# Attention over sorted edges: one stream of 512-edge groups replaced by four streams, one per 32-partition quadrant

### What is the reference?

```python
q = (x @ Wq).reshape(n, H, DQK)                      # H = 8, DQK = DV = 16
x_e = x[src]                                         # "dst" of this layer's edge list is src
wk, wv = mlp2(edge_attr_64, k_...), mlp2(edge_attr_64, v_...)
k = tensor_product(x_e, edge_attr_9, wk, Cqk)        # sum over 9 harmonics, times wk
v = tensor_product(x_e, edge_attr_9, wv, Cv)
attn = einsum('ehd,ehd->eh', q[dst], k)
amax = segment_max(attn, dst)
ex = exp(attn - amax[dst])
denom = segment_sum(ex, dst)
upd = segment_sum(v * (ex / (denom[dst] + 1e-16))[..., None], dst) @ W_out
out = batch_norm(x @ W_self + upd)
```

### What was edited?

The padded edges are cut into four consecutive stretches of 202 tiles, and group g takes tile g of each (`by_group` reorders the inputs on the host). The scores of the four tiles go to four quadrants of 32 partitions, 128 columns wide, so the scans are 128 columns wide too. The shifted scores and the factors for carried columns are turned on TensorE, exponentials are taken from PSUM after the turn, and the values `vw` are transposed before they are weighted. The sums and denominators of g-1 stand ahead of the turn of the exponents of g in TensorE's queue. GpSimd scales four carried columns for a group, one for each stream. A new stage, `join_streams`, scales and joins the columns at the three borders and copies the four column ranges into one table for the next stage. The setup also makes a small table that marks the groups of each stream's first node.

```diff
@@ -1274,51 +1289,48 @@
                 act.wait_ge(z_ready, KC * g + c + 1)
                 nc.scalar.copy(z_hi[p][:, c, :], z[:, c % 2, :]).then_inc(high_sb, 1)
+            def exponentials(g, p):
+                act.wait_ge(et_ps, g + 1)
+                if not (is_first(g, 0) or is_first(g, 1)):
+                    act.wait_ge(added, STEPS * (g - 1))
+                nc.scalar.activation(et[p][:], b_attn[:, 0:P + TG], ACT.Exp).then_inc(et_sb, 1)
             def body(g, n, p, next, front, back):
                 q = 1 - p
+                old = not (is_first(g, 0) or is_first(g, 1))
                 if next:
                     high(g + 1, q, 0)
-                if not (is_first(g, 0) or is_first(g, 1)):
+                    high(g + 1, q, 1)
+                if old:
+                    empty_num(g - 2, p)
+                if next:
+                    high(g + 1, q, 2)
+                if old:
                     empty_den(p)
                 if next:
-                    high(g + 1, q, 1)
-                    high(g + 1, q, 2)
+                    high(g + 1, q, 3)
                     hidden(g + 1, q)
-                    high(g + 1, q, 3)
                 if front:
                     act.wait_ge(w_ps, g + 1)
                     if not is_first(g, 0):
                         act.wait_ge(vw_ready, g)
                     nc.scalar.activation(wk[:], b_wk_sum[:], ACT.Identity, bias=sb["L2_k_b2"][:, 0:1]).then_inc(w_sb, 1)
-                if front:
                     nc.scalar.activation(wv[:], b_wv_den[:], ACT.Identity, bias=sb["L2_v_b2"][:, 0:1]).then_inc(w_sb, 1)
-                if back:
-                    act.wait_ge(ex_sb, g)
-                    for t in range(TG):
-                        mine = slice(t * COLG, (t + 1) * COLG)
-                        nc.scalar.copy(ex_packed[mine, :], ex[q][mine, t * P:(t + 1) * P]).then_inc(packed, 1)
-                    act.wait_ge(vt_ps, g)
-                    nc.scalar.copy(vt[:], b_hid_vt[:].rearrange("p (t c) -> p t c", t=TG)).then_inc(vt_sb, 1)
-                    act.wait_ge(et_ps, g)
-                    nc.scalar.copy(et[:], b_wv_den[:, 0:TG * COLG].rearrange("p (t c) -> p t c", t=TG)).then_inc(et_sb, 1)
+                if has_two(g):
+                    take_rows(*in_two(g, n, p))
                 if front:
                     make_onehot(g, p)
-                if has_two(g):
-                    take_rows(*in_two(g, n, p))
-                if back:
-                    empty_num(g - 1, q)
-                if front:
-                    act.wait_ge(shifted, 2 * g + 2)
-                    nc.scalar.activation(ex[p][:], ex[p][:], ACT.Exp).then_inc(ex_sb, 1)
+                    exponentials(g, p)
                 if is_first(g, G):
+                    empty_num(G - 1, q)
                     empty_den(q)
             def first(g, n, p):
                 take_rows(g, n, p)
-                for c in range(3):
+                for c in range(KC - 1):
                     high(g, p, c)
                 hidden(g, p)
-                high(g, p, 3)
                 take_rows(*after(g, n, p))
             stage_idx(0, 0)
             def add(g, p):
                 bases = window_bases(nc, mybir.EngineType.Pool, sb, TG * g)
-                factor = ex[p][:, GE:GE + 1].unsqueeze(1).to_broadcast([P, 2, 1])
-                pool.wait_ge(ex_sb, g + 1)
+                pool.wait_ge(et_sb, g + 1)
                 pool.wait_ge(sum_sb, COPIES * (g + 1))
                 pool.wait_ge(low_ready, (KC - 1) * (min(g + 4, G) if isinstance(g, int) else g + 4))
+                pool.sem_inc(pool_go, 1)
                 if not is_first(g, 0):
                     pool.wait_ge(added, STEPS * g)
-                pool.sem_inc(pool_go, 1)
-                first_col = sb["acc_den"][:, :, bass.ds(bases[0], 1)]
-                pool.tensor_tensor(first_col, first_col, factor, ALU.mult).then_inc(added, 1)
+                    pool.sem_inc(pool_go, 1)
                 for t in range(TG):
-                    pool.wait_ge(added, STEPS * g + t + 1)
-                    if t == TG - 1:
-                        pool.wait_ge(topped, min(g + 3, G) if isinstance(g, int) else g + 3)
+                    first_col = sb["acc_den"][:, :, t:][:, :, bass.ds(bases[t], 1)]
+                    factor = et[p][:, P + t:P + t + 1].unsqueeze(1).to_broadcast([P, 2, 1])
+                    pool.tensor_tensor(first_col, first_col, factor, ALU.mult).then_inc(added, 1)
+                for t in range(TG):
+                    pool.wait_ge(added, STEPS * g + TG + t)
                     pool.sem_inc(pool_go, 1)
-                    window = sb["acc_den"][:, :, bass.ds(bases[t], P)]
+                    window = sb["acc_den"][:, :, t:][:, :, bass.ds(bases[t], P)]
                     pool.tensor_tensor(window, window, sums[p][:, :, t, :], ALU.add).then_inc(added, 1)
             pool.memset(sb["acc_den"][:], 0.0).then_inc(acc_clear, 1)
...
@@ -1407,8 +1419,10 @@
                 if not first:
                     sp.wait_ge(topped, g - 1)
                     sp.sem_inc(sp_go, 1)
-                sp.dma_start(mask[p][:, 0:GE], dram["dst_step"][bass.ds(g * GE, GE)].partition_broadcast(P)
-                             ).then_inc(mask_in[p], 16)
+                for t in range(TG):
+                    sp.dma_start(mask[p][t * COLG:(t + 1) * COLG, 0:P],
+                                 dram["dst_step"][bass.ds(g * GE + t * P, P)].partition_broadcast(COLG)
+                                 ).then_inc(mask_in[p], 16)
             for p in two:
                 load(p, 0, p, True)
@@ -1432,7 +1446,9 @@
                 if not is_first(g, 0):
                     pe.wait_ge(hid_sb, 2 * g)
                 if not (is_first(g, 0) or is_first(g, 1)):
-                    pe.wait_ge(shifted, 2 * (g - 1))
+                    pe.wait_ge(vx_ready, g - 1)
+                    pe.wait_ge(et_sb, g - 1)
+                    pe.sem_inc(pe_go, 1)
                 nc.tensor.matmul(b_hid_vt[:, 0:GE // 2], sb["L2_w1"][0:D, :], feat[p][0:D, :], start=True, stop=True)
                 nc.tensor.matmul(b_attn[:, 0:GE // 2], sb["L2_w1"][D:P, :], feat[p][D:P, :], start=True,
                                  stop=True).then_inc(hid_ps, 1)
@@ -1482,41 +1498,48 @@
                     nc.tensor.matmul(b_wv_den[:], sb["L2_w2"][D:P, :], hid[p][D:P, :], start=True,
                                      stop=True).then_inc(w_ps, 1)
                     last_part(g, p).then_inc(k_ps, 1)
+                if has_two(g):
+                    prepare(*in_two(g, n, p))
+                if front:
                     split_product(b_v, "L2_Cv", g, p, False).then_inc(v_ps, 1)
-                if back:
-                    pe.wait_ge(vx_ready, g)
-                    if next:
-                        pe.wait_ge(hid_sb, 2 * (g + 2) - 1)
-                    for t in range(TG):
-                        mm = nc.tensor.transpose(b_hid_vt[:, t * P:(t + 1) * P], vx[:, t * P:(t + 1) * P], sb["ident"][:])
-                    mm.then_inc(vt_ps, 1)
-                if front:
                     pe.wait_ge(u_ready, g + 1)
                     if next:
                         pe.wait_ge(hid_sb, 2 * (g + 2))
-                    nc.tensor.matmul(b_attn[:], sb["head_sum"][:], u[:], start=True, stop=True).then_inc(attn_ps, 1)
+                    else:
+                        pe.wait_ge(et_sb, g)
+                    for t in range(TG):
+                        mm = nc.tensor.matmul(b_attn[t * COLG:(t + 1) * COLG, 0:P], sb["head_sum"][:, 0:COLG],
+                                              u[:, t * P:(t + 1) * P], start=True, stop=True)
+                    mm.then_inc(attn_ps, 1)
+                    pe.wait_ge(vw_ready, g + 1)
+                    if not next:
+                        pe.wait_ge(vx_ready, g)
+                    for t in range(TG):
+                        mm = nc.tensor.transpose(b_hid_vt[:, t * P:(t + 1) * P], vw[p][:, t * P:(t + 1) * P],
+                                                 sb["ident"][:])
+                    mm.then_inc(vt_ps, 1)
+                if next:
+                    pick_q(*after(g, n, p))
                 if back:
                     if front:
                         pe.wait_ge(w_sb, 2 * (g + 1))
                     else:
                         pe.wait_ge(sum_sb, COPIES * (g - 1))
-                    pe.wait_ge(packed, TG * g)
-                    nc.tensor.transpose(b_wv_den[:, 0:P], ex_packed[:], sb["ident"][:]).then_inc(et_ps, 1)
-                if next:
-                    pick_q(*after(g, n, p))
-                if has_two(g):
-                    prepare(*in_two(g, n, p))
-                if back:
-                    pe.wait_ge(vt_sb, g)
+                    pe.wait_ge(vx_ready, g)
                     pe.wait_ge(onehot_ready, g)
                     for t in range(TG):
-                        nc.tensor.matmul(b_wk_sum[:, t * P:(t + 1) * P], vt[:, t, :], onehot[q][:, t, :],
```

(212 more changed lines are left out.)

47 lines of the change are left out of this document (26 added, 21 removed).

### What did one profiled run look like?

The page is one execution under the profiler, slowest core; times in us unless marked ns, Lnnn a source line. Parts: engine busy times, 40 slices in busy tenths (PEclk is TensorE's granted clock), DMA queues, the critical chain, the costliest instruction groups (busy, mean ns, idle before and its releaser), DMA issues. The chain is left out here.

```text
span 4749.0 us, 93479 instructions
## 1 busy us (share of the span) xinstructions
PE 4159.9 (88%) x21268; PEld 2933.5 (62%) x21268; DVE 3671.3 (77%) x7892; ACT 2762.9 (58%) x7136; POOL 2268.4 (48%) x2659
## 2 busy tenths in 40 slices
PE   4999879699999999999999999999987777777776
PEld 2444444566666666666666666666665666666665
DVE  8999755499999999999999999999973555555554
ACT  3888600288888888888888888888861100000000
POOL 2000000255555555555555555555531777777774
PEclk9999879699999999999999999999995555555555
DMA  2222145488877888778877878877751333333332
GB/s 87 108 85 105 81 187 215 109 174 171 174 171 171 172 170 173 171 172 172 172 171 170 173 174 173 173 170 172 171 113 31 78 76 76 77 76 76 78 76 47
DMA packets 576478, 639.81 MB, mean 135 GB/s; under 512 B 204472, under 2 KB 416248, under 8 KB 572482
## 3 DMA queue, kind: packets, MB, share of 16 engines
q1 hardware_dynamic: 517362, 554.10, 48.9%
q0 software_dynamic: 52288, 81.11, 8.7%
q10 hardware_dynamic: 6736, 3.53, 0.3%
HBM read 584.50 MB, written 53.94 MB: 134 GB/s over the span
## 5 line engine op out<-in xcount | busy, mean ns | idle before, releaser
L1337 POOL DMA_INDIRECT attn_rows<-x_twice,attn_idx x808 | 865.2, 1071 | 284.6 <-issue 261.8
L1717 POOL DMA_INDIRECT msg_rows<-a_rows,msg_idx x808 | 780.2, 966 | 366.8 <-issue 217.7
L1359 POOL TENSOR_TENSOR acc_den<-acc_den,attn_sums 128x256 f32 x808 | 552.3, 684 | 581.3 <-DVE attn_top L1603 442.9
L1756 PE MATMUL msg_at_dst<-msg_bwin,msg_pick 128*128 128x64 f32 x1616 | 397.6, 428 | 269.7 <-DVE msg_pick L1782 249.5
L1695 ACT ACTIVATE msg_msg<-msg_pre 128x256 f32<-128x256 f32 x202 | 84.1, 417 | 942.5 <-DVE msg_pre L1796 942.5
L1756 PEld LDWEIGHTS msg_at_dst<-msg_bwin,msg_pick 128*128 128x128 f32 x1616 | 359.8, 328 | 350.1 <-DVE msg_pick L1782 325.6
L1565 DVE TENSOR_TENSOR attn_z<-attn_xt,attn_sh 128x512 f32<-128x512 f32 x808 | 539.5, 688 | 36.2 <-ACT attn_xt L1252 12.9
L1570 DVE TENSOR_TENSOR attn_z_lo<-attn_z,attn_z_hi 128x512 fp32r<-128x512 f32 x808 | 558.7, 691 | 0.2
L1275 ACT CAST attn_z_hi<-attn_z 128x512 fp32r<-128x512 f32 x808 | 500.5, 619 | 81.1 <-DVE attn_z L1565 69.4
L1796 DVE TENSOR_TENSOR msg_pre<-msg_rows,msg_at_dst 128x256 f32<-128x256 f32 x202 | 85.1, 421 | 438.5 <-DMA msg_rows<-a_rows,msg_idx 438.5
L1361 POOL MEMSET acc_den<- 128x6656 f32 x1 | 5.6, 5644 | 853.9 <-POOLq L93 853.9
(11 more groups left out here) (288 smaller groups left out, 10235.1 us busy)
## 6 DMA issues: line engine op xcount, KB each, us to landing
attn_sh<-in_edge_sh SPq DMA_DIRECT2D x404, 640.0 KB, 8.1
attn_qwin<-q_rows SPq DMA_DIRECT2D x808, 64.0 KB
counts<-chunk SPq DMA_DIRECT2D x15, 3100.0 KB, 9.4
chunk_late<-counts SPq DMA_DIRECT2D x15, 3100.0 KB, 10.5
attn_dst<-dst_near SPq DMA_DIRECT2D x202, 128.0 KB
attn_feat<-in_edge_feat SPq DMA_DIRECT2D x404, 64.0 KB
attn_mask<-dst_step SPq DMA_DIRECT2D x202, 128.0 KB
msg_dst<-dst_near SPq DMA_DIRECT2D x202, 128.0 KB, 2.9
```

Of the source, the lines that this page charges most:

```text
L1337: pool.indirect_dma_start(rows[p][:, t, :], None, dram["x_twice"], bass.IndirectOffsetOnAxis(ap=idx[p][:, t:t + 1], axis=0)).then_inc(rows ...
L1359: pool.tensor_tensor(window, window, sums[p][:, :, t, :], ALU.add).then_inc(added, 1)
L1717: pool.indirect_dma_start(rows[p][:, t, :], None, dram["a_rows"], bass.IndirectOffsetOnAxis(ap=idx[p][:, t:t + 1], axis=0)).then_inc(rows_ ...
L1756: mm = nc.tensor.matmul(at_dst[p][:, t * D:(t + 1) * D], pick[p][:, t, :], bwin[p][:, t, :], start=True, stop=True)
```

### How long did it take before?

| what | before |
|---|---|
| time, median of three | 4768.04 us |
| span of the profiled execution | 4749.0 us |
| TensorE busy, whole span | 4159.9 us (88%) |
| VectorE busy | 3671.3 us (77%) |
| ScalarE busy | 2762.9 us (58%) |
| GpSimd busy | 2268.4 us (48%) |
| in 281 us of the attention (2000 to 2281 us): TensorE, VectorE, ScalarE, GpSimd busy | 271.99, 258.15, 234.87, 155.55 us |
| granted TensorE clock and DMA share in the same stretch | 1.00, 0.81 |
| forward scan (line 1600), 202 of them | 1280 ns each |

### What was expected?

The prediction took TensorE, occupied almost throughout, to bound each group, with two new waits making the period about 13.6 us. It summed 4768 + 121 for the loop + 35 for joining to about 4925 us, range 4800 to 5010.

### What happened to the run time?

New time over old: 1.0406, so slower.

The changed kernel takes 4963.33 us (median of four runs, 4959.78 to 4964.29), against 4770.2 us of the kernel before in the same comparison: 1.0406 times as long, with a 95% interval of 1.0391 to 1.042. It is slower, by about 193 us.

What follows compares the result with a forecast made beforehand.

Steps and rivals of the forecast that it cites:

- TensorE waits for ScalarE to empty the denominators' bank: Key products to wk product: TensorE wants the bank at 3.48 us, copies end at about 4.45, adding about 1.0 us a group.
- the copies' end: ScalarE's four denominator copies done about 4.45 us after the products' start; before the change 3.31 us.
- The wait for vw: TensorE's transposes wait for VectorE's 0.69 us pass plus 0.25 handover, against 0.43 of head sums: about 0.5 us more.
- TensorE's own work: TensorE's work in a group without the two new waits: about 12.05 us.
- The head sums: On TensorE in each group, falling from 1.12 us to about 0.43 us.
- The turn: TensorE's added work in a group: about 0.15 us, which the prediction gave for the small spread product.
- The forecast period: Time of one group in the attention loop: about 13.6 us, 0.6 us longer than before.
- the loop's loss: Attention loop over 202 groups: 0.6 us longer each, 121 us.
- The joining stage: New stage behind the loop: some 17 us of copies, about 35 us with its small steps.
- the chain of small steps: In the joining stage, besides the copies: taken as long again as their some 17 us.
- The way to the other side: ScalarE empties the bank in time, only the vw wait is real: period 12.6 us, about 4718 us; faster 0.16.

### Why was the prediction right, and which of its terms were off?

The prediction was 4925 us, slower, in a range of 4800 to 5010; the kernel takes 4963.33 us against 4770.2 us.

- **Main cause: TensorE waits for ScalarE to empty the denominators' bank.** In the changed kernel the exponents of a group are turned (transposed on TensorE) just before the next key products. ScalarE's exponential, VectorE's weighting, low part and next product, and ScalarE's third cast stand in line behind the turn, and the four denominator copies behind them. The matmul that makes the next weights `wk` waits for these copies, since the one right behind it overwrites the denominators' bank; it starts 4.56 us after the first key product instead of 3.48, with 0.92 us of idle TensorE. With only these copies moved ahead of the third cast the ratio to the kernel before went from 1.0406 to 1.000, and the period of a group from 13.76 to 12.82 us. The forecast for the copies' end was 4.45 us after the products' start; it is 2109.14 - 2104.72 = 4.42.
- **The wait for vw was seen and sized rightly.** The transposes now read vw (the values times their weights), which VectorE makes only after the last value product. Forecast about 0.5 us, measured 0.52 us idle; with the selection of q rows put in between, the ratio went to 1.0228 and the period fell by 0.39 us, while the wait for the bank grew from 17.7 to 21.9 us in 281 us of the loop.
- **The place of the turn counts, through the first wait.** Turning the exponents ahead of the sums of the group before took the ratio to 1.0222: 0.40 us of the 0.94 that moving the copies gave; the wait for the bank fell from 17.7 to 5.7 us in 281 us of the loop, and the wait for vw stayed.
- **TensorE's own work was sized too low.** The forecast gave 12.05 us a group without the two waits. Measured are 13.81 us in one group, of which 1.08 are the later start for the bank and 0.52 the wait for vw: 12.21 are left. The head sums took only 0.96 us of TensorE's time before, not the 1.12 us that their row shows, as the matmul behind them starts before they end, so the narrow form saved 0.54 and not 0.69 us. The turn costs 0.31 us where the old one took 0.11: 0.20 more, not 0.15. The forecast period was so 13.6 us where the mean is 13.76, and the loop's loss 121 us where it is 156.
- **The joining stage, which joins the four streams behind the loop, was sized too high:** 35 us forecast, 25.4 measured. The copies took 3719.82 to 3735.35 us, near the 17 forecast, but the chain of small steps ahead of them about 10 us and not as much again. That the total came out within 38 us owes something to luck, as the two errors partly cancel: 157 us more than before were forecast, 193 measured.
- **The way to the other side was priced wrongly.** It said that, with the bank emptied in time, the period is 12.6 us and the time 50 us below the kernel before. When that was done the period was 12.82 us and the ratio 1.000: the loop gained 0.16 us a group on the kernel before, 32 us, and the joining stage took 25 of them back. Most of the miss is again TensorE's own work: 12.21 with the 0.52 us for vw makes 12.73. VectorE waited about 1.0 us a group for the transfers of harmonics there, which the forecast did not look at, but TensorE's waits in 281 us were 10.9 us for vw and 0.4 us for the bank; the harmonics held it up once the wait for vw was gone too, when its wait for the bank came back with 8.1 us.

The removed work (293 us of VectorE, 446 us of ScalarE) bought no time, since neither engine ended the group. That a gain can be had was shown: with the copies moved, the q rows moved and the harmonics loaded ahead of the masks the kernel took 4613.7 us, 0.9719 of the kernel before, with TensorE busy 280.83 of 281 us and a period of 12.17 us. How much the early load of harmonics would give with the copies moved alone, without the q rows, was not tried.

### What carries over to other kernels?

When an operation is moved in one engine's queue, follow what hangs on it through every in-order queue down to the next use of a shared PSUM bank: here less than 0.2 us of slack behind ScalarE's copies became 0.92 us of idle TensorE, and the order of one cast and four copies on ScalarE was worth 4% of the kernel. Work taken off engines that don't end the group gave nothing here until the waits of the one that does were gone. After each wait that is removed look for the next one: two edits worth 0.94 and 0.39 us together gave 0.91 us, until a load that stood behind an unrelated wait in its queue was put ahead of it.

### What did the runs show of the hardware?

- **Four small DMA issues cost more than one large one in the queue that issues them.** Splitting one mask load of 128 partitions x 512 columns into four of 32 x 128 cut its bytes to a quarter and raised its issue time on SyncE from 0.33 to about 2.0 us, all of it in front of the 1.3 MB of harmonics of the next group. In the kernel with the copies and the q rows moved, putting the harmonics' load ahead of the masks took the same transfers from 164 to 176 GB/s and the group from 12.85 to 12.17 us; what the four issues cost by themselves was not tried. The Trainium skill, "DMA: Bandwidth & Descriptors", section "Anatomy of one DMA — SWDGE (gpsimd) path", says that DMA engines do not wait on semaphores and that any such wait happens in the issuing sequencer before dispatch; SyncE's rows agree, as the harmonics' issue stood 5.2 us behind masks that wait for a scan although the harmonics' own buffer needs no scan.
- **A scan's time does not shrink in proportion to its width.** The forward and backward scans and the subtraction behind them, in the attention after (2000 to 2281 us):

```profile
L1633 DVE TENSOR_TENSOR_SCAN attn_run<-attn_mask,attn_run,attn_b_attn 128x128 f32<-128x128 bf16 x21 | 9.9, 471 | 0.0
...
L1636 DVE TENSOR_TENSOR_SCAN attn_top<-attn_mask,attn_run 128x128 f32<-128x128 bf16 x20 | 8.5, 425 | 0.7
...
L1639 DVE TENSOR_TENSOR attn_below<-attn_b_attn,attn_top 128x128 f32<-128x128 f32 x20 | 5.8, 291 | 0.7
```

The subtraction before, in the same stretch:

```profile
L1608 DVE TENSOR_TENSOR attn_ex<-attn_b_attn,attn_top 128x512 f32<-128x512 f32 x21 | 14.5, 692 | 2.9
```

The forward scan fell from 1280 ns at 512 columns to 471 at 128: (1280 - 471) / 384 = 2.1 ns a column, and about 200 ns that stay, by a line through these two widths. The subtraction fell from 692 to 291 ns, 1.04 ns a column. The Trainium skill, "DVE: opcode table, instruction layouts, handler registers and perf-mode slots", section "Datapath and trigger behaviour", says that the scan's program runs at half throughput; the two slopes agree.
- **Quadrant matmuls are cheap together.** Eight passes of 128 columns into four quadrants of 32 partitions took 0.42 us, where two of 512 columns into all 128 partitions held TensorE for 0.96 us.
